# Attention, up- and down-projection of a small vision layer on two halves of the TensorE array, in a new order

### Which function is being tuned?

```python
az = a @ z
z = 0.25 * z @ (13.0 * I - az @ (15.0 * I - az @ (7.0 * I - az)))      # 6 rounds
...
a12 = attn1 @ attn2_inv
out = a12 @ (attn3 @ v) + conv(v, res_kernel)
h = h + x_attn_in + out @ w_out + b_out
...
z = layernorm(h)
mask = one_hot(top_k(z @ Wg + bg, 2)).sum(axis=-2)
hid = gelu(einsum("td,edh->teh", z, W1) + b1)
y = einsum("teh,ehd->ted", hid, W2) + b2
h = h + einsum("ted,te->td", y, mask)
```

### What was edited?

Behind the rounds the order of all engines is new. The two operands of the attention and of the down-projection are exchanged: `v` and `w2` become the stationary operand and the spread mix and the masked hidden values the moving one, so that the result is turned. Even heads or experts go to output partitions 0 to 63, odd ones to 64 to 127. ScalarE copies both halves to SBUF, and one matmul with `twice` (two identities on top of each other) adds and turns them. The up-projection runs on two row halves: experts 0 to 3 contract over partitions 0 to 63, experts 4 to 7 over 64 to 127. Since a layer-normalised row has the sum zero, the 64th feature is minus the sum of the others; it is taken out, by subtracting the last row of the weights from the first 63, and the bias takes its place. The normalised row is written twice, so that its transpose fills both halves.

```diff
-        wg = v65("wg", 128)
-        w1 = v65("w1", 128).rearrange("p (e h) -> p e h", e=EXPERTS)
...
-        zn = sb("zn", [RMAX, TILES, D])
+        zn = sb("zn", [RMAX, TILES, 2, D])
+        PAIR = EXPERTS + EXPERTS // 2 * HIDDEN
+        wz = sb("wz", [2 * D, PAIR])
+        wlast = sb("wlast", [2 * D, PAIR])
...
+        ffnT = sb("ffnT", [2 * D, 2, RMAX])
+        attT = sb("attT", [2 * D, 2, RMAX])
+        twice = sb("twice", [2 * D, D])
...
-        def B_MIX(t): return (0, 1, 7, 4, 0)[t]
-        def B_FFN(t): return t % 2
-        B_ATT, B_MISC, B_UP, B_PICK = 2, 3, 4, 6
+        def B_MIX(t): return (0, 1, 7, 6, 0)[t]
+        def B_ATT(t): return 2 + t % 2
+        def B_FFN(t): return 3 if t == TILES - 1 else 0
+        AT_TURNED = 128
+        B_MISC, B_UP, B_PICK = 1, 4, 6
...
-                 ("zT", zT[D:, :, :], 0.0), ("zT", zT[D:D + 1, :, :], 1.0),
+                 ("zn", zn[:, :, :, D - 1:D], 1.0), ("wz", wz[D:, 0:EXPERTS], 0.0), ("wlast", wlast[:], 0.0),
...
+            first = slice(col65["wg"][0], col65["w1"][0] + EXPERTS // 2 * HIDDEN)
+            second = slice(col65["w1"][0] + EXPERTS // 2 * HIDDEN, n65)
+            for rows, cols, at in ((0, first, 0), (D, second, EXPERTS)):
+                sp.dma_start(wz[rows:rows + D - 1, at:], p65_in[0:D - 1, cols]).then_inc(wz_loaded, 16)
+                sp.dma_start(wz[rows + D - 1:rows + D, at:], p65_in[D:D + 1, cols]).then_inc(wz_loaded, 16)
+            sp.wait_ge(pool_setup, filled("wlast"))
+            for rows, cols, at in ((0, first, 0), (D, second, EXPERTS)):
+                sp.dma_start(wlast[rows:rows + D - 1, at:], p65_in[D - 1:D, cols].broadcast_to(
+                    [D - 1, cols.stop - cols.start])).then_inc(wz_loaded, 16)
...
+            pool.wait_ge(pool_setup, filled("wz"))
+            pool.wait_ge(wz_loaded, 6 * 16)
+            nc.gpsimd.tensor_tensor(wz[:, :], wz[:, :], wlast[:, :], ALU.subtract).then_inc(wz_ready, 1)
...
+            nc.scalar.activation(warm[:, :], exponent[:, :], ACT.Gelu)
...
-            first_x(1, done + 2)
-            spread_x(0, total + 1)
-            first_x(2, done + 3)
-            spread_x(1, total + 2)
-            first_x(3, done + 4)
-            spread_x(2, total + 3)
+            for t in range(1, TILES - 1):
+                first_x(t, done + t + 1)
+                spread_x(t - 1, total + t)
+            first_x(4, done + 5)
             spread_mix(0)
-            first_x(4, done + 5)
             spread_mix(1)
-            spread_x(3, total + 4)
-            spread_mix(2)
-            spread_x(4, total + 5)
 
             def gelu(t, half):
...
+            def ffnT_out(t):
+                p = t % 2
+                act.wait_ge(ffnT_done, t + 1)
+                if t >= 2:
+                    act.wait_ge(ffn_done, t - 1)
+                nc.scalar.copy(ffnT[:, p, 0:R[t]], bank(B_FFN(t), 2 * D, R[t])).then_inc(ffnT_ready, 1)
+
+            def attT_out(t):
+                p = t % 2
+                act.wait_ge(attT_done, t + 1)
+                if t >= 2:
+                    act.wait_ge(att_done, t - 1)
+                nc.scalar.copy(attT[:, p, 0:R[t]], bank(B_ATT(t), 2 * D, R[t])).then_inc(attT_ready, 1)
+
             def z_out(t):
                 act.wait_ge(zt_done, t + 1)
-                nc.scalar.copy(zT[0:D, t, 0:R[t]], bank(B_MISC, D, R[t])).then_inc(zT_ready, 1)
-
-            nc.scalar.activation(warm[:, :], exponent[:, :], ACT.Gelu)
+                nc.scalar.copy(zT[:, t, 0:R[t]], bank(B_MISC, 2 * D, R[t])).then_inc(zT_ready, 1)
+
+            attT_out(0)
+            spread_mix(2)
+            spread_x(3, total + 4)
+            spread_x(4, total + 5)
+            attT_out(1)
+            attT_out(2)
+            z_out(0)
             spread_mix(3)
-            z_out(0)
+            gelu(0, 0)
+            pick_out(0)
+            gelu(0, 1)
+            z_out(1)
+            gelu(1, 0)
+            attT_out(3)
+            pick_out(1)
             spread_mix(4)
-            for t in range(TILES):
+            z_out(2)
+            gelu(1, 1)
+            ffnT_out(0)
+            attT_out(4)
+            for t in range(2, TILES):
                 gelu(t, 0)
                 pick_out(t)
-                gelu(t, 1)
                 if t + 1 < TILES:
                     z_out(t + 1)
+                gelu(t, 1)
+                ffnT_out(t - 1)
+            ffnT_out(TILES - 1)
...
+                tt(twice[:, :], ident[:, 0:D], ident[:, D:], ALU.add).then_inc(setup_done, 1)
...
-            second_x(0, total + 1)
             spread_q(TILES - 1, total)
-            second_x(1, total + 2)
-            spread_x(0, total + 1)
-            second_x(2, total + 3)
-            spread_x(1, total + 2)
+            for t in range(3):
+                second_x(t, total + t + 1)
+                spread_x(t, total + t + 1)
             second_x(3, total + 4)
-            spread_x(2, total + 3)
             mix_out(0)
             spread_mix(0)
-            second_x(4, total + 5)
             mix_out(1)
             spread_mix(1)
-            spread_x(3, total + 4)
+            second_x(4, total + 5)
             mix_out(2)
             spread_mix(2)
-            spread_x(4, total + 5)
...
-                ts(zn[r, t, :], h2[r, t, :], moments[r, t, 0:1], rstd[r, t, 0:1], ALU.subtract, ALU.mult
+                ts(zn[r, t, :, 0:D - 1], h2[r, t, None, 0:D - 1].broadcast_to([R[t], 2, D - 1]), moments[r, t, 0:1], rstd[r, t, 0:1], ALU.subtract, ALU.mult
...
             attention_out(0)
+            spread_x(3, total + 4)
             normalise_h2(0)
+            spread_x(4, total + 5)
+            attention_out(1)
             mix_out(3)
+            choose(0)
+            normalise_h2(1)
+            attention_out(2)
             spread_mix(3)
-            attention_out(1)
-            normalise_h2(1)
+            choose(1)
+            pick_hidden(0, 0)
+            normalise_h2(2)
             mix_out(4)
+            pick_hidden(0, 1)
             spread_mix(4)
-            for t in range(TILES):
-                choose(t)
-                if t + 2 < TILES:
-                    attention_out(t + 2)
-                    normalise_h2(t + 2)
-                pick_hidden(t, 0)
-                pick_hidden(t, 1)
-                result(t)
+            attention_out(3)
+            choose(2)
+            normalise_h2(3)
+            pick_hidden(1, 0)
+            result(0)
+            pick_hidden(1, 1)
+            attention_out(4)
+            choose(3)
+            normalise_h2(4)
+            pick_hidden(2, 0)
+            result(1)
+            pick_hidden(2, 1)
+            choose(4)
+            pick_hidden(3, 0)
+            pick_hidden(3, 1)
+            result(2)
+            pick_hidden(4, 0)
+            pick_hidden(4, 1)
+            result(3)
+            result(4)
...
-            stream(6, B_ATT)
+            stream(3, B_ATT(0))
 
             def attention(t):
                 r = slice(0, R[t])
                 pe.wait_ge(mixbd_ready, t + 1)
                 pe.wait_ge(mixbd_act_ready, t + 1)
-                if t >= 1:
-                    pe.wait_ge(h2_read, t)
-                for k in range(HEADS):
-                    last = mm(bank(B_ATT, R[t], D), mixbd[r, t, k, 0:R[t]], v[r, t, k * D:(k + 1) * D],
-                              start=(k == 0), stop=(k == HEADS - 1))
-                last.then_inc(att_done, 1)
+                if t >= 2:
+                    pe.wait_ge(h2_read, t - 1)
+                low, high = ps[0:D, B_ATT(t), 0:R[t]], ps[D:2 * D, B_ATT(t), 0:R[t]]
+                for k in range(0, HEADS, 2):
+                    mm(low, v[r, t, k * D:(k + 1) * D], mixbd[r, t, k, 0:R[t]], start=(k == 0), stop=(k == HEADS - 2))
+                    last = mm(high, v[r, t, (k + 1) * D:(k + 2) * D], mixbd[r, t, k + 1, 0:R[t]],
+                              start=(k == 0), stop=(k == HEADS - 2))
+                last.then_inc(attT_done, 1)
+
+            def turn_attention(t):
+                pe.wait_ge(attT_ready, t + 1)
+                mm(ps[0:R[t], B_ATT(t), AT_TURNED:AT_TURNED + D], attT[:, t % 2, 0:R[t]], twice[:, :], start=True, stop=True
+                   ).then_inc(att_done, 1)
 
             def turn_z(t):
                 pe.wait_ge(zn_ready, t + 1)
                 if t >= 1:
                     pe.wait_ge(pickT_ready, 2 * t)
-                nc.tensor.transpose(bank(B_MISC, D, R[t]), zn[0:R[t], t, :], ident[0:R[t], 0:R[t]]
-                                    ).then_inc(zt_done, 1)
+                nc.tensor.transpose(bank(B_MISC, 2 * D, R[t]), zn[0:R[t], t].rearrange("p s d -> p (s d)"),
+                                    ident[0:R[t], 0:R[t]]).then_inc(zt_done, 1)
 
             def gates(t):
                 if t == 0:
-                    pe.wait_ge(bias_loaded, 32)
-                    pe.wait_ge(ffn_loaded, 32)
-                    pe.wait_ge(pool_setup, filled("zT"))
+                    pe.wait_ge(bias_loaded, 16)
```

(133 more changed lines are left out.)

### Where does the old version spend its time?

The page is one execution under the profiler, slowest core; times in us unless marked ns, Lnnn a source line. Parts: engine busy times, 40 slices in busy tenths (PEclk is TensorE's granted clock), DMA queues, the critical chain, the costliest instruction groups (busy, mean ns, idle before and its releaser), DMA issues.

```text
span 157.1 us, 6798 instructions
## 1 busy us (share of the span) xinstructions
PE 144.3 (92%) x2881; PEld 124.5 (79%) x2881; DVE 121.7 (77%) x337; ACT 100.3 (64%) x294; POOL 20.2 (13%) x43
## 2 busy tenths in 40 slices
PE   6989978989999799999999999999868999999884
PEld 2648636666555699999999999999758998898783
DVE  0146999996986999999999999999897725654532
ACT  2426184674743999999999999999778121403411
POOL 7975403330000000000000000000001110101000
PEclk9999999999999969999999999999996559999999
DMA  5991000000000000000000000000000000000000
GB/s 159 370 285 26 0 6 0 0 6 0 0 4 0 4 4 4 4 4 4 0 0 0 0 0 0 0 6 4 4 0 2 4 0 4 4 12 0 8 8 9
DMA packets 2321, 3.71 MB, mean 24 GB/s; under 512 B 902, under 2 KB 1277, under 8 KB 2302
## 3 DMA queue, kind: packets, MB, share of 16 engines
q1 hardware_dynamic: 1808, 2.63, 5.7%
q10 hardware_dynamic: 494, 0.80, 1.4%
HBM read 3.30 MB, written 0.14 MB: 22 GB/s over the span
## 4 chain that ended last, share of the span: by engine, by line
DVE 51%; PE 27%; issue 11%; POOL 6%; ACT 4%; DVEq 0%; POOLq 0%
DVE bd L261 12%; DVE qbd L261 10%; PE ps L1120 6%; PE ps L1146 6%; PE ps L1175 6%; DVE x L717 5%; DVE q L727 5%; DVE score L631 2%; PE ps L945 2%; DVE hidm L842 2%; PE ps L897 1%; POOL kT L310 1%; DVE xc L618 1%; POOL bd L310 1%; POOL rstd L315 1%
## 5 line engine op out<-in xcount | busy, mean ns | idle before, releaser
L410 ACT ACTIVATE bd<-x,cst 119x272 f16<-119x272 f16 (+1 forms) x63 | 30.8, 533 | 0.7 <-DVE x L711 0.2
L261 DVE TENSOR_TENSOR bd<-x,blocks 119x1360 f16<-119x1360 f16 (+1 forms) x35 | 29.6, 845 | 0.0
L1055 PE MATMUL ps<-q,qbd 119*128 119x34 f16 (+1 forms) x960 | 29.0, 178 | 0.0
L1055 PE MATMUL ps<-x,bd 119*128 119x34 f16 (+1 forms) x960 | 27.8, 180 | 0.9 <-DVE bd L261 0.9
L1055 PEld LDWEIGHTS ps<-x,bd 119*128 119x128 f16 (+1 forms) x960 | 27.3, 97 | 1.3 <-DVE bd L261 1.2
L1055 PEld LDWEIGHTS ps<-q,qbd 119*128 119x128 f16 (+1 forms) x960 | 27.5, 96 | 0.0
L410 ACT ACTIVATE qbd<-q,cst 119x272 f16<-119x272 f16 (+1 forms) x54 | 26.4, 533 | 0.3
L261 DVE TENSOR_TENSOR qbd<-q,blocks 119x1360 f16<-119x1360 f16 (+1 forms) x30 | 25.4, 845 | 0.0
L543 ACT ACTIVATE hid<-ps 128x476 f32<-128x476 f32 (+1 forms) x10 | 5.3, 534 | 21.2 <-PE ps L1146 21.2
L351 POOL TENSOR_TENSOR rstd<-powarg,exponent 119x1 f32<-119x1 f32 (+1 forms) x5 | 2.8, 551 | 106.0 <-DVE powarg L810 106.0
L1040 PE MATMUL ps<-units,times 119*128 119x170 f16 (+1 forms) x60 | 14.2, 237 | 0.2 <-DVE x L711 0.2
(11 more groups left out here) (134 smaller groups left out, 245.2 us busy)
## 6 DMA issues: line engine op xcount, KB each, us to landing
x_sb<-x_l_dram SPq DMA_DIRECT2D x4, 357.0 KB, 5.5
p<-p_dram SPq DMA_DIRECT2D x2, 256.0 KB, 8.5
p<-p_dram ACTq DMA_DIRECT2D x1, 320.0 KB, 6.9
cst<-cst_dram ACTq DMA_DIRECT2D x1, 303.5 KB, 4.0
x_sb<-x_l_dram SPq DMA_DIRECT2D x1, 204.0 KB, 7.5
p<-p_dram SPq DMA_DIRECT2D x1, 192.0 KB, 2.6
p<-p_dram ACTq DMA_DIRECT2D x1, 130.5 KB, 5.5
out_dram<-res SPq DMA_DIRECT2D x4, 29.8 KB
```

What stands on the lines that cost most here:

```text
L261: return engine_tt(dst[r, t, :, :, 0:n * ROWS].rearrange("p s h (g c) -> p (s h) g c", c=ROWS), src[r, t].rearrange("p s h c -> p (s h) c" ...
L410: last = nc.scalar.activation(dst[r, t, :, :, ROWS * g:ROWS * g + ROWS].rearrange("p s h c -> p (s h) c"), src[r, t].rearrange("p s h c -> ...
L1055: last = mm(out, spread_parts[r, t, i, k, :], parts[r, t, :, k, :], start=False, stop=(k == HEADS - 1 and i + j == 2))
```

### How fast was the old version?

| | |
|---|---|
| time, median of 3 | 160.16 us (160.13 to 160.17) |
| the profiled execution | 158.94 us, span 157.1 us |
| busy PE, PEld, DVE, ACT, POOL | 144.3, 124.5, 121.7, 100.3, 20.2 us |
| granted TensorE clock, mean | 0.955 |

### What happened to the run time?

The edit saved 6.9% of the run time.

The changed kernel takes 149.3 us (147.77 to 150.43, four runs) where the kernel before takes 160.14 us: a ratio of 0.931, with a 95% interval of 0.922 to 0.940. The profiled execution took 147.77 us, its span is 145.7 us, and its mean granted clock 0.988.

The account below looks back on a forecast made before the run. TensorE was taken to set the pace behind the rounds, with VectorE the next limit. Products 9 us, shorter wait 1, clock minus 2, not all reaching the end: about 6 us less, 154.0 us, range 149.5 to 158.5.

Parts of the forecast that it names:

- halves overlap: Attention, up- and down-projection: halves run side by side, each product about half; 0.9 us saved in up and down, 0.75 in attention.
- what the turns cost: Per tile: two extra transposing matmuls and their wait give back some 0.5 us of about 2.5 us saved.
- The forecast's worst case: Halves don't overlap, ten turns with copies cost 0.4 us each, low clock lasts to the end: 162 us; no separate chance.
- the saving on TensorE: Attention, up- and down-projection over 4.6 tiles: net some 9 us of TensorE work saved, after the turns.
- VectorE and the hand-overs: Last 37 us: kept hand-overs, two new ScalarE copies per tile and VectorE as next limit keep some saving from the end.
- a loss of 2 for the clock: Behind the rounds: a TensorE with more gaps may keep the low clock for longer, taking 2 us back.
- That loss of 2 us: VectorE as next limit over the last 37 us: the forecast's sum was 6 where its terms make 8.
- The forecast's VectorE work: Last 37 us: VectorE at about 3 of each 5 us, so 22 us of work.
- the shorter wait: Between the rounds and the first attention: a shorter wait gives about 1 us.
- The fear: Behind the rounds: an emptier TensorE keeps the low clock longer, 2 us back; in the worst case, to the end.
- the two losses of 2 us: Behind the rounds: 2 us for a longer low clock, and the drop from 8 to 6 for VectorE as next limit.
- The direction: Whole kernel: faster by over 0.2%, chance 0.84; within 0.2%, 0.04; slower by over 0.2%, 0.12.

### Why the forecast had the direction right and the size wrong

**The main cause.** The gain comes from matmuls on two halves of the array that run side by side, in an order that lets TensorE go on without waiting for VectorE. Kernel before: 160.1 us. The new order alone: 160.6. The halves alone: 169.4, and 157.9 with idle matmuls that hold the clock. Both together: 149.3. Both, but with all of it on one half so that nothing can overlap: 165.9. The last pair is the plainest proof: the same order, copies and turns, 16.6 us apart, and still 13.2 us apart between single runs of nearly the same mean clock (163.6 us at 0.968, 150.4 at 0.965). That the order is needed too is shown at the full clock: the halves in the old order, with the idle matmuls, took 157.5 us in the fastest run, the changed kernel 149.7, both at a mean clock of 1.00. The idle matmuls take 0.65 us of the chain in each of the two last tiles; even at that price in all five tiles, 3.3 us, some 4.5 us remain for the order.

**How it looks in the chain.** A step is the time from ScalarE's copy of the chosen experts of one tile to that of the next. It went from 5.50 us in the kernel before (the last one) to 4.11. This is the last step of the changed kernel, with a little more ahead of it (start us, us, what):

```profile
135.02 0.35 PE ps L1262 x2
135.37 0.12 PE ps L1228
...
135.52 0.24 ACT pickTb L567
...
136.98 0.25 PE ps L1252
...
138.15 0.25 PE ps L1219
...
139.19 0.35 PE ps L1262 x2
```

From L1252 to L1219 is the down-projection with its bias, 136.98 to 138.15, 1.17 us; from there to L1262 the up-projection, 1.04 us. With the new order on the whole array they take 1.93 and 1.79 us. That is 1.51 us less, and the turn of the result (L1262) gives 0.35 back: 1.16 us, against a measured difference of 1.05 between the steps of the two kernels (5.16 and 4.11 us). VectorE's choice of the experts stands nowhere in this step; in the kernel before it stood in the chain for 1.3 us of each of the last two tiles (145.22 to 146.52 us for the first of them).

**Right: that halves overlap, and what that saves.** The forecast gave it three chances in four and 0.9 us for each of up and down, 0.75 for attention. Measured were 0.75 for up and 0.76 for down, against the new order on the whole array, and 0.8 for the first attention (1.85 us before, 114.10 to 115.14 us after). The Trainium skill, TensorEngine Tiling (Array Packing), Key Properties, says that different tiles can load weights and multiply in parallel; by that the trace agrees, with the first matmuls of both halves of an up-projection starting together, at 129.57 us. The same section says that changing the mode drains TensorE. A cost fits: the first pair of the up-projection takes 0.25 to 0.30 us in the chain and the others 0.10 to 0.11. No run here isolates it.

**Too low: what the turns cost.** Two extra turns with their waits were put at 0.5 us a tile. One turn alone takes 0.35 us in the chain. The last step, which has one turn and no attention, takes 5.78 us with everything on one half (149.85 to 155.63) and 5.16 us with the new order on the whole array: 0.6 us for one turn with what comes with it. In the medians these two kernels are 5.3 us apart (165.9 and 160.6), about 1.2 us a tile. The forecast's worst case, halves that don't overlap with turns at 0.4 us each, was put at 162 us; the kernel that shows it, all on one half, took 165.9. So the saving on TensorE, put at 9 us, was about 7. As an estimate from the chains: 1.05 us a tile for up and down with their turn, 0.45 for attention less its turn, times 4.6 tiles, is 6.9 us. Two single runs at mean clocks of 0.967 and 0.965, of the new order alone and of the changed kernel, differ by 6.5 us (156.9 and 150.4).

**Wrong: that VectorE and the hand-overs would take a part of it back.** The terms of the forecast were 9 us for the products, 1 for a shorter wait ahead of the first attention and a loss of 2 for the clock, which makes 8; its sum was 6, as VectorE would become the next limit. That loss of 2 us doesn't show where the forecast put it, in the last 37 us. Behind 122 us VectorE doesn't stand in the chain until the last result (143.69 us), although it was busier than TensorE from 120 to 130 us (4.32 against 3.71 and 4.69 against 4.42 of 5 us): the new order gives it the choice of one tile while TensorE works on the products of others. The step fell by 1.39 us (5.50 to 4.11). The mistake was to read the limit off busy shares. VectorE was the limit earlier: from 112 to 122 us the chain goes mostly through its `mix`, normalisation and choice. The forecast's VectorE work was also too large, 22 us over the last 37, where the trace of the kernel before has 19.0.

**Wrong: the shorter wait.** The first attention starts no earlier (113.97 and 114.10 us). What starts earlier is the second, at 115.84 us instead of 118.52, because it no longer stands behind the mix of tile 3 and VectorE's reading of the first result. The forecast had no term for what the order gains there and in the choice.

**Wrong in sign here: the clock.** Two microseconds were put down as a loss, for an emptier TensorE that stays at 1.2 GHz for longer. In the profile of the changed kernel the clock never fell behind the rounds. In the kernel before it stood at 0.50 from about 119 to 129 us, and the chain there has these rows (L1120 is the attention, L1146 the up-projection):

```profile
118.52 2.89 PE ps L1120 x16
...
125.87 1.80 PE ps L1146 x8
127.67 0.20 PE ps L1152
127.87 1.65 PE ps L1146 x8
```

The second and third attention took 2.89 and 3.29 us instead of 1.85 and 1.71, and the up-projection of tile 0 3.45 instead of 1.83: about 4.2 us, some 3.5 of them within the 5.8 us by which the first copy of the choice comes earlier. So the clock gave, as an estimate, 4 us at most, where 2 were to be lost. It is not the main cause. Of the changed kernel's four runs the one with the lowest mean clock, 0.965, took 150.4 us, 8.5 us under the profiled execution of the kernel before (158.9 us at 0.955). And idle matmuls in the gap of the kernel before, which kept most of the low clock away, gained 1.2 us by the medians and 2.2 by the ratio; the run of that kernel with a mean clock of 0.988 took 157.0 us, the changed kernel's with the same mean clock 147.8.

The fear itself was sound, though: the halves in the old order ran at 0.50 from about 118 us to the end, and holding the clock there was worth at least 11.5 us (169.4 to 157.9). With the same halves, copies and turns in the new order the clock did not stay low to the end. It isn't kept up by that order alone, however: with the new order on the whole array, on one half, and with the matmuls of one half queued behind each other, the profiles show 0.50 for 5 us and more, and then the clock came back.

The direction was forecast for the right reason, the overlap, though without the order's part in it. The size was missed by the two losses of 2 us that did not come, by the clock's gain, and by a gain of the order that had no term; that the saving of the products was put 2 us too high, and a wait was counted for 1 us, hid part of the miss.

**What stays open.** Why the clock stays up in the changed kernel. With the new order on the whole array TensorE was busy 4.32 of 5 us between 110 and 115 us and the clock fell at about 117; with the change it was busy 3.91 and the clock stayed. Also open is the split of the 10.8 us: the gains of halves and order don't add up, since in the profiles of each alone the clock is low for longer than in the changed kernel, and the kernel with idle matmuls pays for them in its own time. The new order alone with the clock held was not run, so what that order is worth at the full clock is known only from its last step (0.34 us less than before) and one run (156.9 us at a mean clock of 0.967). The comparisons at equal mean clocks rest on single runs, and a mean over the whole execution doesn't say where the clock was low.

### What carries over to other kernels?

Products with 64 output columns or 64 input rows can be cut in two halves of the array that really run at the same time; count 0.6 of the time for ones like these (1.04 against 1.79 us, 1.17 against 1.93), and add a copy and a turn where the operands are exchanged, here some 0.6 us for each. Without the overlap these made the kernel 5.7 us slower than no change. Do it together with an order that has other tiles' matmuls between a product and its small dependent steps; here the order alone gained nothing in the median, and the halves alone lost 9 us, through the low clock. When TensorE's work is cut, look at the granted clock of the result first: with the halves in the old order the low clock cost at least 11.5 us, more than the whole change gained. And don't take the engine with the larger busy share for the limit; look for it in the chain.

### What did the hardware show that was not expected?

- The halves overlap even when they aren't queued alternately. With four instructions of one half ahead of four of the other in the down-projection, both started at 131.99 us and ran in step. With eight and eight in the up-projection the overlap was partial, 1.6 us instead of 1.04.
- The clock stayed at 0.50 although TensorE was recorded busy for 5.00 of 5 us (120 to 125 us in the kernel before and with the new order alone), and it stayed there for nearly 50 us with the halves in the old order, at 3.7 to 5.00 us busy of 5. In the changed kernel it stayed at 1.00 with TensorE busy 3.71 of 5 us. The busy share of a profile doesn't tell whether the clock will come back.
